# Lists of rows for the expert blocks: from a scatter into blocks to lists formed by one-hot products and a fetch per block

**Profiler page.** One profiled execution on the slowest core, in us unless ns is written; L12 is line 12 of the kernel. 1 busy time (PEld: TensorE's weight loads), 2 busy tenths in 40 slices (PEclk: granted clock), 3 DMA queues, 4 the chain that ended last, 5 costly groups with the idle time before them and its releaser, 6 DMA issues. The chain is left out here.

```text
span 1290.6 us, 21476 instructions
## 1 busy us (share of the span) xinstructions
PE 1019.9 (79%) x8507; PEld 802.6 (62%) x8507; DVE 526.8 (41%) x1281; ACT 371.1 (29%) x850; POOL 246.4 (19%) x268
## 2 busy tenths in 40 slices
PE   7888897798987979855998489439994898509994
PEld 7466485454746779744998264339992555408994
DVE  0483764454236475541222562512225254621222
ACT  0434534233332313212443211202221244403220
POOL 0100694331010000222322000022221000041221
PEclk9888988798997989956999699659996999658997
DMA  9500000000020000086643594054433800026443
GB/s 370 147 1 1 0 1 1 3 1 1 1 71 2 2 3 4 3 168 203 217 151 99 130 206 77 0 169 145 144 125 87 162 1 1 1 65 214 151 151 107
DMA packets 53410, 109.23 MB, mean 85 GB/s; under 512 B 6232, under 2 KB 34768, under 8 KB 53184
## 3 DMA queue, kind: packets, MB, share of 16 engines
q1 hardware_dynamic: 37232, 83.65, 23.5%
q0 software_dynamic: 5856, 13.20, 3.0%
q10 hardware_dynamic: 10224, 11.01, 2.7%
HBM read 89.51 MB, written 18.34 MB: 84 GB/s over the span
## 5 line engine op out<-in xcount | busy, mean ns | idle before, releaser
L2042 PE MATMUL psum<-moe_w,moe_hidden 128*128 128x192 f32 x552 | 99.4, 331 | 0.0
L251 PE MATMUL psum<-ident,normed 128*96 128x128 f32 (+1 forms) x168 | 35.5, 344 | 75.1 <-DVE normed L242 61.6
L2042 PEld LDWEIGHTS psum<-moe_w,moe_hidden 128*128 128x128 f32 x552 | 88.6, 190 | 2.9
L1990 POOL DMA_INDIRECT returned_rows<-moe_rows,moe_goes_to x46 | 48.8, 1062 | 183.3 <-DVE moe_rows L2118 183.3
L2118 DVE TENSOR_SCALAR moe_rows<-psum 128x192 f32<-128x192 f32 x46 | 16.5, 358 | 158.9 <-PE psum L2042 158.9
L251 PEld LDWEIGHTS psum<-ident,normed 128*96 128x96 f32 (+1 forms) x168 | 21.5, 157 | 87.4 <-DVE normed L242 46.0
L2027 PE MATMUL psum<-moe_rowsT,moe_w 128*128 128x128 f32 x552 | 71.6, 281 | 0.0
L2027 PEld LDWEIGHTS psum<-moe_rowsT,moe_w 128*128 128x128 f32 x552 | 69.7, 197 | 0.6 <-ACT moe_rowsT L2070 0.3
L2103 DVE COPY moe_w<-experts_w 128x1158 f32 (+1 forms) x46 | 35.0, 763 | 51.5 <-issue 29.2
L2089 ACT ACTIVATE moe_hidden<-psum,moe_w 128x128 f32<-128x128 f32 x138 | 38.2, 375 | 59.8 <-PE psum L2032 59.8
L2011 PE MATMUL psum<-ident,moe_rows 128*128 128x128 f32 x46 | 15.1, 327 | 49.0 <-DMA moe_rows<-block_rows 49.0
(11 more groups left out here) (486 smaller groups left out, 2282.4 us busy)
## 6 DMA issues: line engine op xcount, KB each, us to landing
moe_w<-moe_w_dram SPq DMA_DIRECT2D x46, 576.0 KB, 3.8
switch_w<-switch_w_dram SPq DMA_DIRECT2D x23, 576.0 KB, 3.9
block_rows<-zero_row SPq DMA_DIRECT2D x3, 2219.5 KB, 13.6
experts_w<-moe_w_dram SPq DMA_DIRECT2D x2, 2304.0 KB, 18.7
experts_w<-moe_w_dram SPq DMA_DIRECT2D x6, 768.0 KB, 22.8
experts_w<-switch_w_dram SPq DMA_DIRECT2D x1, 4608.0 KB, 35.1
experts_w<-switch_w_dram SPq DMA_DIRECT2D x3, 1536.0 KB, 38.0
patches<-patches_dram ACTq DMA_DIRECT2D x8, 512.0 KB, 11.9
```

Of the source, the lines that this page charges most:

```text
L251: last = pe.transpose(jobs.bank(key)[0:n, i * P:(i + 1) * P], self.XN[:, 2 * q + i, lo:lo + n], self.c.ident[:, :])
L1990: nc.gpsimd.indirect_dma_start(c.returns, at, xs[:, b, 1:1 + D], None).then_inc(soft["returned"], 16)
L2042: last = pe.matmul(c.bank[2 * u][:, 0:D], hid[b % 2][:, m, :], r2[b % RING2][:, m, :], start=(m == 0), stop=(m == FT - 1))
```

**Timings so far.**

| | before |
|---|---|
| median of 3 runs, us | 1294.96 (1292.82 to 1295.68) |
| profiled execution: time, span, us | 1292.31, 1290.6 |
| TensorE, weight loads busy, us | 1019.9 (79%), 802.6 (62%) |
| VectorE, ScalarE, GpSimd busy, us | 526.8 (41%), 371.1 (29%), 246.4 (19%) |
| mean DMA rate | 85 GB/s |

**Task.**

```python
logits = xf @ gate_w.T
probs = jax.nn.softmax(logits, axis=-1)
top_w, top_i = jax.lax.top_k(probs, K)                       # K = 2
top_w = top_w / (jnp.sum(top_w, axis=-1, keepdims=True) + 1e-09)
...
padded = jnp.zeros((E, cap, D), x.dtype).at[se, pos].set(xf[pt])
hidden = jax.nn.gelu(jnp.einsum('ecd,edh->ech', padded, w1) + b1[:, None, :], approximate=False)
out = jnp.einsum('ech,ehd->ecd', hidden, w2) + b2[:, None, :]
expert_out = out[se, pos] * pw[:, None]
final = jnp.zeros((T, D), x.dtype).at[pt].add(expert_out)
```

**Patch.** The normalized tokens are written in their own order to a table in HBM at the start of each route (twice in `moe1` and `moe3`, once per choice). Softmax no longer precedes the picks. For each tile of 128 tokens and each choice a one-hot matrix of the row's lane, scaled by the row's number, is made (12 of 16 on VectorE, 4 on GpSimd; 6 and 2 in `switch`); TensorE multiplies it by a one-hot matrix of the row's block, and a second product gathers the result into the list of rows of each block. Blocks 0 and 1 are fetched by list from the table with one indirect DMA each inside the route's stage, blocks 2 to 7 at the start of the expert stage, and block b + 8 after the result of block b has been sent. Unused slots fetch row 0. The zeroing, the scatters, the read in chunks and the second copy of the rows are gone. In `moe1` b2, before a product of gates and b2 in the route, is loaded to all partitions and added on VectorE when a block's result is taken; the loads of w1 are split between two queues. The returned rows are read back in one DMA per choice.

```diff
+class Route:
+    def __init__(self, c, name, mem):
+        self.c, nc = c, c.nc
+        self.xs = mem.enter_context(nc.sbuf_tensor(name + "_rows", [P, BLOCKS, D], F32))
...
+    def fetch(self, b):
+        at = bass.IndirectOffsetOnAxis(ap=self.source[:, b:b + 1], axis=0)
+        self.c.nc.gpsimd.indirect_dma_start(self.xs[:, b, :], None, self.c.token_rows, at).then_inc(
+            self.c.soft[f"rows_in{b // 2}"], 16)
...
+def write_rows(c, eng, k, rows):
+    eng.dma_start(c.token_rows[k * T:(k + 1) * T, :].rearrange("(t p) d -> p t d", p=P), rows[:, :, :]).then_inc(
+        c.soft["rows_out"], 16)
...
+class Places:
...
+        self.by_pool = [j for j in range(self.n) if j % 4 == 3]
...
+    def place(self, pe, bank, s):
+        pe.wait_ge(s["blocks_ready"], 1)
+        by_pool = by_vector = 0
+        for j in range(self.n):
+            if j in self.by_pool:
+                by_pool += 1
+                pe.wait_ge(s["pool_hot"], by_pool)
+            else:
+                by_vector += 1
+                pe.wait_ge(s["vector_hot"], by_vector)
+            k = j % 4
+            last = pe.matmul(bank[32 * k:32 * k + 32, 0:P], self.in_block[:, j, :], self.hot[:, j, :], start=(j < 4),
+                             stop=(j >= self.n - 4), tile_position=(0, 32 * k))
+        return last
+    def gather(self, pe, bank, s):
+        pe.wait_ge(s["listed"], 1)
+        return pe.matmul(bank[:, 0:32], self.listed[:, :], self.c.gather32[:, :], start=True, stop=True)
+    def pool_part(self, pool, s):
+        pool.wait_ge(s["lanes_ready"], 1)
+        for j in self.by_pool:
+            self.one_hot(self.c.nc.gpsimd, j).then_inc(s["pool_hot"], 1)
+    def one_hot(self, eng, j):
+        return eng.tensor_scalar(self.hot[:, j, :], self.c.lanes[:, :], self.lane[:, j:j + 1], self.c.pair_ids[:, j:j + 1],
+                                 ALU.is_equal, ALU.mult)
+    def prefix(self, dve, step, s):
+        a, b, d, e = (m[:, :, :] for m in self.sums)
+        at = lambda m, back: m[:, PAD - back:PAD - back + NT, :]
+        tt = self.c.nc.vector.tensor_tensor
+        step.then(tt(at(b, 0), at(a, 0), at(a, 1), ALU.add))
+        step.then(tt(at(d, 0), at(b, 0), at(b, 2), ALU.add))
+        tt(at(e, 0), at(d, 0), at(d, 4), ALU.add).then_inc(s["prefixed"], 1)
+    def find(self, dve, step, jobs, s, route):
...
+        dve.wait_ge(*jobs.ready(("count",)))
+        step.then(nc.vector.tensor_tensor(self.mine[:, :, :, :], self.ones[:, :, :, :], counts.unsqueeze(1).to_broadcast(shape), ALU.mult))
+        step.then(nc.vector.tensor_reduce(rank, self.mine[:, :, :, :], AX.X, ALU.add))
...
+        nc.vector.scalar_tensor_tensor(self.lane[:, :], self.block[:, :], -float(P), self.rank[:, :], ALU.mult, ALU.add
+                                       ).then_inc(s["lanes_ready"], 1)
...
+        nc.vector.tensor_tensor(self.in_block[:, :, :], c.block_number[:, :].unsqueeze(1).to_broadcast([P, n, 32]),
+                                self.block[:, :].unsqueeze(2).to_broadcast([P, n, 32]), ALU.is_equal).then_inc(s["blocks_ready"], 1)
+        dve.wait_ge(s["lanes_ready"], 1)
+        for j in range(n):
+            if j not in self.by_pool:
+                self.one_hot(nc.vector, j).then_inc(s["vector_hot"], 1)
+        dve.wait_ge(*jobs.ready(("place",)))
+        nc.vector.tensor_copy(self.listed[:, :], jobs.bank(("place",))[:, 0:P]).then_inc(s["listed"], 1)
+        dve.wait_ge(*jobs.ready(("gather",)))
+        listed = jobs.bank(("gather",))[:, 0:BLOCKS]
+        nc.vector.tensor_scalar(route.source[:, :], listed, -float(RETURNS), 0.0, ALU.add, ALU.max).then_inc(s["source_ready"], 1)
+        nc.vector.tensor_tensor(route.goes_to[:, :], listed, c.slot_number[:, :], ALU.max)
...
+    def fetch_first(self, pool, s, route):
+        pool.wait_ge(s["source_ready"], 1)
+        pool.wait_ge(self.c.soft["rows_out"], self.c.soft_at["rows_out"])
+        for b in range(FIRST_ROWS):
+            route.fetch(b)
...
-def route_top2(c, router, gate, slots, block_expert, eps, b2=None, load=None):
+def route_top2(c, router, gate, route, eps, load=None):
...
-            if load:
-                block.sync(load)
+            c.soft_at["rows_out"] += 32
+            @block.sync
+            def _(sp):
+                write_rows(c, sp, 0, c.XN)
+                if load:
+                    load[0](sp)
             @block.gpsimd
             def _(pool):
...
-                for k in range(2):
-                    scatter_rows(c, pool, (c.XNX, second)[k], slots, k, (s["slots_ready"], k + 1))
...
+                places.clear_pads(pool, s)
+                places.pool_part(pool, s)
+                places.fetch_first(pool, s, route)
...
-                nc.scalar.copy(second[:, :, 1:RW], c.XN).then_inc(s["second_ready"], 1)
-                act.wait_ge(s["shifted"], 1)
-                nc.scalar.activation(probs[:, :, :], probs[:, :, :], ACT.Exp).then_inc(s["exped"], 1)
+                write_rows(c, act, 1, c.XN)
+                if load:
+                    load[1](act)
+                act.wait_ge(s["shifted"], 2)
+                nc.scalar.activation(rest[:, :, :], rest[:, :, :], ACT.Exp).then_inc(s["exped"], 1)
+                nc.scalar.activation(m2[:, :], m2[:, :], ACT.Exp).then_inc(s["exped"], 1)
...
-                softmax_rows(c, dve, step, s, probs[:, :, :], (mx[:, :], sm[:, :]), shape)
...
-                dve.wait_ge(*jobs.ready(("count",)))
-                places.find(dve, step, jobs, (one1, one2), slots, block_expert)
...
+                places.prefix(dve, step, s)
+                nc.vector.tensor_tensor(rest[:, :, :], logits[:, :, :], tops[:, 0, :].unsqueeze(2).to_broadcast(shape),
+                                        ALU.subtract).then_inc(s["shifted"], 1)
+                nc.vector.tensor_tensor(m2[:, :], tops[:, 1, :], tops[:, 0, :], ALU.subtract).then_inc(s["shifted"], 1)
+                places.find(dve, step, jobs, s, route)
...
-        for t in range(NT):
-            step.then(nc.vector.tensor_tensor(counts[:, t + 1, :], counts[:, t, :], both[:, 1, t, :], ALU.add))
...
-        for k, one in enumerate(picks):
-            step.then(nc.vector.tensor_tensor(self.where[:, :, :], counts[:, 0:NT, :], one[:, :, :], ALU.mult))
-            step.then(nc.vector.tensor_reduce(self.slot[:, :], self.where[:, :, :], AX.X, ALU.add))
-            nc.vector.tensor_copy(slots[:, k, :], self.slot[:, :]).then_inc(jobs.sems["slots_ready"], 1)
-            dve.wait_ge(jobs.sems["slots_ready"], k + 1)
...
-def reset_rows(c, sp):
-    c.rows_zeroed_at += 16
-    sp.dma_start(blocks_of(c.block_rows), c.zero_row[:, :].unsqueeze(1).to_broadcast([P, BLOCKS, RW])).then_inc(
-        c.rows_zeroed, 16)
-def scatter_rows(c, pool, rows, slots, k, ready):
-    pool.wait_ge(*ready)
-    pool.wait_ge(c.rows_zeroed, c.rows_zeroed_at)
-    for t in range(NT):
-        at = bass.IndirectOffsetOnAxis(ap=slots[:, k, t:t + 1], axis=0)
-        c.nc.gpsimd.indirect_dma_start(c.block_rows, at, rows[:, t, :], None).then_inc(c.soft["scattered"], 16)
...
-        rows = c.returns[RETURNS:RETURNS + 2 * T, :].rearrange("(t p k) d -> p t k d", p=P, k=2)
+        rows = c.returns[RETURNS:RETURNS + 2 * T, :].rearrange("(k t p) d -> p t k d", p=P, k=2)
         for n in range(4):
-            sp.dma_start(self.outs[:, 2 * n:2 * n + 2, :, :], rows[:, 2 * n:2 * n + 2, 0:self.K, :]).then_inc(
-                c.soft[f"back{n}"], 16)
+            for k in range(self.K):
+                sp.dma_start(self.outs[:, 2 * n:2 * n + 2, k, :], rows[:, 2 * n:2 * n + 2, k, :]).then_inc(
+                    c.soft[f"back{n}"], 16)
...
-    CHUNKS = [(0, 2), (2, 6), (6, 12), (12, 18), (18, BLOCKS)]
+    AHEAD = 8
...
+                for b in range(FIRST_ROWS, AHEAD):
+                    route.fetch(b)
                 for b in range(BLOCKS):
-                    if b in first_group_of:
-                        pool.wait_ge(s["numbered"], first_group_of[b] + 1)
                     pool.wait_ge(s["outputs_taken"], b + 1)
                     at = bass.IndirectOffsetOnAxis(ap=goes_to[:, b:b + 1], axis=0)
-                    nc.gpsimd.indirect_dma_start(c.returns, at, xs[:, b, 1:1 + D], None).then_inc(soft["returned"], 16)
+                    nc.gpsimd.indirect_dma_start(c.returns, at, xs[:, b, :], None).then_inc(soft["returned"], 16)
+                    if b + AHEAD < BLOCKS:
+                        route.fetch(b + AHEAD)
...
-                            pe.wait_ge(s[f"chunk{first_group_of[b]}"], 16)
+                        pe.wait_ge(*route.fetched(b))
...
-                act.wait_ge(soft["scattered"], done["scattered"])
-                for n, (lo, hi) in enumerate(CHUNKS):
-                    act.dma_start(xs[:, lo:hi, :], blocks_of(c.block_rows)[:, lo:hi, :]).then_inc(s[f"chunk{n}"], 16)
...
-                    if b in first_group_of:
-                        n = first_group_of[b]
-                        lo, hi = CHUNKS[n]
```

(138 more changed lines are left out.)

209 lines of the change are left out of this document (113 added, 96 removed).

**After the run.** The kernel now needs 1.5% less time.

| | before | after |
|---|---|---|
| median, us | 1294.65 (4 runs, 1292.82 to 1295.68) | 1275.72 (4 runs, 1273.56 to 1276.48) |
| ratio to before | | 0.9853 (0.9836 to 0.9870) |
| profiled execution: time, span, us | 1292.31, 1290.6 | 1275.40, 1273.7 |

What follows compares the result with a forecast made beforehand. The prediction took a serial chain of picks, slots, GpSimd scatters, landing and reading back to end each route while TensorE idles. Savings of 11 (moe1) + 17 (moe3) + 10 (switch) - 1 (reading back) = 37 us gave 1258 us, range 1247 to 1271.

Steps and rivals of the forecast that it cites:

- the list of rows costs about 2 us more than the slots did: In each route: without softmax but with one-hots and products, the list is ready about 2 us after the slots were.
- the first product about 12 us after the list: Route into expert stage: two fetches, a landing, the stage boundary and fetches of blocks 2 and 3 take about 12 us.
- a landing of 2.5 us: Behind the list: after two fetches (2.6 us) the fetched rows land in 2.5 us.
- 17 us for moe3: Wait before moe3's first product: 17 us saved, as nothing else ends later there.
- 29 - 14: First product 29 us after the slots before the change, 14 after it: 15 us saved.
- the weights end the wait near 587: In moe1: full DMA engines and 2.4 MB more, some 11 us, end the wait near 587; 11 us saved.
- the reading back itself: Returned rows after the expert stages: reading back in twice as many DMAs costs about 1 us.
- the expert loops stay bound by TensorE: Expert loops: fetches run eight blocks ahead, so TensorE still sets their time.
- The rival by which every fetch by row lands too late: Expert stages: 69 fetches each 1 us late for TensorE, 69 us lost against 37 won, time 1327; slower 0.05.

**Why half of the forecast gain came.**

The reason that the forecast gave for the gain was right: before the change the end of each route was set by scatters that GpSimd issues one after another. With 14, 7 and 14 of the 16, 8 and 16 scatters taken out of the kernel before, and nothing else changed in the routes, one run took 1256.4 us, 39 less than the 1295.1 of the kernel before on the same chip, and 41 less between the logits and the first expert product. The change takes all of them out, and so gains; it gives half of that back. By stretch of the profiled executions (their spans are 1290.6 and 1273.7, a difference of 16.9; that of the medians is 18.9):

| stretch, us | before | after | difference | forecast |
|---|---|---|---|---|
| up to the first route's logits | 558.2 | 557.1 | -1.2 | none |
| logits to first product: moe1 | 41.2 | 35.2 | -6.0 | -11 |
| switch | 35.0 | 28.0 | -7.0 | -10 |
| moe3 | 41.7 | 29.7 | -12.0 | -17 |
| three expert loops, to the last result | 323.2 | 322.0 | -1.2 | 0 |
| last result to reading back, three times | 14.1 | 18.3 | +4.2 | 0 |
| reading back to the next logits, twice, and to the end | 277.2 | 283.4 | +6.2 | +1 |
| sum | 1290.6 | 1273.7 | -16.9 | -37 |

1. *Right: the list of rows costs about 2 us more than the slots did.* In moe1 and moe3 it came 14 us after the logits, the slots 12. In switch, with half the one-hots, it came 1.6 us sooner than the slots.

2. *Wrong: "the first product about 12 us after the list".* It came 16.4 us after it in switch, 15.8 in moe3 and 21.3 in moe1. This is the larger part of the miss, 13 of 20 us (38 forecast for the three stretches, 25 measured). The first leg was priced well: in switch and moe3 the stage opened 4.8 and 4.6 us after the list, where the forecast had 5.1 for two fetches and a landing of 2.5 us. The second leg was not: from the opening to the first product the forecast left 6.9 us (12 less 5.1), and it took 11.1 to 11.6 (before the change 6.6, 9.8 and 7.4). Blocks 2 and 3 are asked for only when the expert stage has opened, at the moment when the sync engine starts four loads of w2 of 576 KB. The trace shows two delays. GpSimd first clears the semaphores of the stage before, 16 to 19 of them at 0.07 us each; in switch its first fetch came 2.0 us after TensorE's first turn of the stage (844.49 against 842.54). Then the fetch shares the DMA engines with w2: blocks 2 and 3 were turned 6.6 us after block 3's issue. As TensorE turns four blocks before its first product, it stood for 8.5 us with blocks 0 and 1 already turned. Two runs show that this wait is the cause. With four blocks fetched inside the route the kernel took 1260.4 us instead of 1275.7, and the second leg 2.8 to 2.9 us. With w2 held back until block 3 had landed it took 1261.7, and the second leg 7.4 to 7.6, the blocks being turned 2.6 us after block 3's issue in switch. A third way, to start the products of blocks 0 and 1 before blocks 2 and 3 are turned, was not tried.

   The price stood in the profile before. The 2.5 us is the median of a view that mixes the scatters with the zeroing of the table and the reading of its blocks in chunks. The scatters of switch did land after 2.3 to 2.5 us, but at a DMA share of 0.20. The longest landing of that view, 14.6 us, is the reading of a chunk at the opening of an expert stage, beside the loads of w2; there the chunk of blocks 2 to 5 took 4.6, 6.4 and 5.3 us in the three layers. The forecast also took 17 us for moe3 where its own sum, 29 - 14, gives 15.

   The Trainium skill, DMA: Bandwidth & Descriptors, section "Issuing engines are not separate DMA queues", says that DMAs started by GpSimd, ScalarE and the sync engine run on the same 16 DMA engines and interleave; the traces agree: the same fetch took 6.6 us beside the loads of w2 and 2.6 without them. Perfetto Trace Analysis, section "DMA Instruction — SWDGE (GPSIMD)", in the same skill says that the profile's row ends when the descriptors are written, not when the data are there; that holds here too: the rows of fetches are 0.95 us long, and the data land 2.6 us or more after the issue.

3. *Partly right: in moe1 the weights delay the opening.* The forecast had the weights end the wait near 587. The DMA engines were full until about 579.5, and the last of the weights landed at 580.8. The first two fetches, issued at 571.4 and 573.0 behind these loads, landed only at 580.0 and 580.7. In all three routes the stage opened 0.2 us after the second fetch had landed, in moe1 at 580.9. (That the loads made these fetches late is read from the trace; no run took them away.) The forecast counted this wait alone; behind it came that for blocks 2 and 3, another 8.4 us. With four blocks fetched in the route, moe1 came to its first product 27.6 us after the logits instead of 35.2.

4. *Missed: the end of the expert stage.* From the last result to the reading back it is 1.6, 1.3 and 1.3 us longer. The stage ends at a barrier, which GpSimd reaches last, and its wait there (its drain) grows with the number of indirect DMAs that it issued in the stage. From the end of the last one to the barrier it is, in switch and moe3, 2.4 us with 23, 3.5 with 42, 3.7 with 44, and 3.9 with 46 in a kernel before that sends each result twice and fetches nothing; in moe1, where GpSimd also issues plain loads, 2.7 became 4.3. That is 1.5 us for 23 more, some 0.065 us each. It is not that the last one lands later: in moe3 it landed 2.3 us after its issue with 23, 42 and 46 alike, and the barrier came 1.0, 2.2 and 2.5 us behind the landing. The change nearly doubles their number by fetching block by block.

5. *Missed: the clock behind moe1.* Of the 6.2 us between the readings back and the next logits or the end, 4.0 lie between moe1 and switch's logits. There 32 router matmuls took 7.0 us instead of 4.0, at 1.2 GHz. The groups of TensorE by line in this stretch, first in the profile before (busy us, mean ns of one, and the idle time ahead of them):

```profile
L2412 PE MATMUL psum<-switch_router,normedT 96*128 96x16 f32 x32 | 4.0, 273 | 0.9 <-DVE normedT L2436 0.9
```

The same group in the profile after:

```profile
L2491 PE MATMUL psum<-switch_router,normedT 96*128 96x16 f32 x32 | 7.0, 374 | 0.9 <-DVE normedT L2519 0.9
```

In the profile before, TensorE was granted 2.4 GHz from 823.4 to 826.8, between two stretches at 1.2; after, the whole stretch from 805.3 to the first expert block lies at 1.2. TensorE's work before it is the same. This is no cost of the fetches: both runs built on the kernel before, with fewer scatters and with each result sent twice, also took 7.0 us for these matmuls, and 121.7 and 119.8 us for the whole stretch, where the profile before has 116.6 and that after 120.6. What makes the clock rise there in the one profile was not settled. For the reading back itself the forecast allowed 1 us, without a row to show it; from moe3's reading back to the end, where little else runs, it is 0.4 us longer.

6. *Right: the expert loops stay bound by TensorE.* From the first product to the last result they take 106.9, 107.4 and 107.7 us, before 107.1, 108.6 and 107.5. The rival by which every fetch by row lands too late did not come about: eight blocks ahead was enough, once the first four were in.

The failed step is thus the price of the way from the list to the first product (12 us forecast, 16.4 and 15.8 measured in switch and moe3), where the fetches of blocks 2 and 3, issued late and beside the loads of w2, cost more than the forecast gave them. A second one is the ending of the stage, taken as free (4.2 us measured). The main cause of the measured gain is the removal of the serial scatters (41 us by themselves between logits and first product). The main cause of its being half is the wait for the fetches of blocks 2 and 3. With four blocks fetched before the stage opens, the first products came 19.5 us earlier in all and the kernel took 15 us less, as part of the wait moved to later blocks; with w2 held back they came 11.7 us earlier and the kernel took 14 us less, of which some 2.6 lie elsewhere.

**What to carry to other kernels.**

A transfer that is asked for where a stage opens costs what the transfers that start beside it make of it, not what its like cost in a quiet route: look at what else the opening triggers, and ask for all that the first product needs before the barrier. When one long step is taken off a chain, price every step that is left from rows with the same DMA load, up to the first useful instruction. And count the indirect DMAs of GpSimd in a stage: besides 1.25 us of issue each, they lengthen the end of the stage (23 more of them by 1.5 us here).

**What was not expected of the hardware.**

GpSimd's drain at the end of a stage grows with the number of indirect DMAs that it issued there: 2.4 us for 23, 3.5 for 42, 3.7 for 44, 3.9 for 46. It outlasts the landing of the last one, by 1.0 us with 23 and 2.5 with 46; in the routes, by 0.2 us with one or two, 0.4 with 8 and 0.7 with 16. By these landings I estimate the cost of one at some 0.04 us up to 23 and 0.06 to 0.08 beyond. Clearing a semaphore on GpSimd costs 0.07 us, which matters when a fetch stands behind nineteen of them. And in one pause of 4.5 us in front of TensorE the granted clock fell from 2.4 to 1.2 GHz and stayed there for 6.8 us, in which a block's twelve output matmuls took 4.05 us instead of 2.22.
